# A twelve-stage decoder on one core: three-part score banks in the quantised cross attention, and a first attention on absorbed low-rank weights

### What does this kernel compute?

```python
# _L0_attn_ref: 16 heads of 128, of which 64 channels take the rotary turn
q_lat = x @ Wq_down                                    # 128 channels
q_nope, q_pe = q_lat @ Wq_up, q_lat @ Wq_rope          # 16 x 64 each
kv_lat = x @ Wkv_down                                  # 64 channels
k_nope, k_pe = kv_lat @ Wk_up, x @ Wk_rope             # 16 x 64 each
v = kv_lat @ Wv_up                                     # 16 x 128
q_pe, k_pe = _apply_rope(q_pe), _apply_rope(k_pe)
q, k = concatenate([q_nope, q_pe]), concatenate([k_nope, k_pe])
scores = where(causal, einsum('bhqd,bhkd->bhqk', q, k) * HD ** -0.5, NEG)
out = einsum('bhqk,bhkd->bhqd', softmax(scores), v)
return out @ Wo
```

```python
# _L3_xattn_ref: 16 heads of 16 channels
q = _fq_sym(q * hd ** -0.5, axis=-1)                   # 8-bit, a scale per row and head
k = _fq_sym(k, axis=-1)
v = _fq_sym(v, axis=2)                                 # a scale per column
attn = softmax(einsum('bhqd,bhkd->bhqk', q, k))        # 2048 x 2048 per head
attn = _fq_unsigned(attn, axis=-1)                     # 0..255, row maximum is 255
return einsum('bhqk,bhkd->bhqd', attn, v) @ Wp + bp
```

### Which lines change?

In the first attention `wk_up` is multiplied into `wq_up` once (`absorbed`), so that scores are taken between a latent query of 64 channels plus 64 turned ones and the latent key itself; `wv_up` is multiplied into `wo` once (`value_out`), so that the weighted sum is taken over the 64 latent channels. Scores and weighted values are computed as 64 by 64 blocks of one sequence and head. The tiles overlap in a deeper pipeline with single turns, softmax operations act on all 16 heads at a time, and the row maximum is subtracted on VectorE so that each exponential and tanh is one ScalarE instruction over 1024 elements in place of sixteen over 64.

In the cross attention a head's scores are split into a pair of banks, a third bank and a single one. Pair and third have two places each, the single has one: seven banks in all, and the eighth holds the weighted values beside the output projection. The exponentials go in the order single, pair, third. One transposing DMA moves a whole head of 2048 keys in place of two of 1024; its buffers hold 8 heads of exponentials and 16 of transposed ones, and the values are weighed up to ten heads later.

```diff
 def causal_attention(core, layer):
+    if layer == 0:
+        return latent_attention(core)
...
+def latent_attention(core):
...
+    LOWER, UPPER = slice(0, SEQ), slice(SEQ, P)
+    HALVES = (LOWER, UPPER)
+        absorbed, value_out = st.sb("absorbed", [QR, NP, 2, LAT]), st.sb("value_out", [P, NP, D])
+        q_lat, kv_lat, kv_rows = st.sb("q_lat", [QR, P]), st.sb("kv_lat", [P, P]), st.sb("kv_rows", [P, 2, 2, LAT])
+        qT, kT = st.sb("qT", [P, 2, NP, P]), st.sb("kT", [P, 2, NP, P])
...
+        area_a, area_b, area_c = core.lower[:, :WIDE], core.lower[:, WIDE:], core.upper[:, :WIDE]
+        small, y = core.upper[:, 2 * BANK:3 * BANK], core.upper[:, 3 * BANK:3 * BANK + D]
+        q_lat_psum, kv_lat_psum, kv_rows_psum = small[:, :P], small[:, P:2 * P], small[:, 2 * P:3 * P]
...
+                def absorb():
+                    pe.wait_ge(up_loaded, 32)
+                    for n in range(NP):
+                        for odd, rows in enumerate(HALVES):
+                            last = nc.tensor.matmul(area_a[:, odd * BANK + n * LAT:odd * BANK + (n + 1) * LAT], wq_up_T[rows, n, :],
+                                                    wk_up_T[rows, n, :], start=True, stop=True)
+                    last.then_inc(absorbed_made, 1)
+                def join_value_out(half):
+                    for n in range(NP // 2):
+                        for odd, rows in enumerate(HALVES):
+                            h = 2 * (half * NP // 2 + n) + odd
+                            last = nc.tensor.matmul(area_c[rows, n * D:(n + 1) * D], wv_up_T[:, h, :], wo[:, h, :],
+                                                    start=True, stop=True)
+                    last.then_inc(value_out_made, 1)
+                def turn(i, parity, at):
+                    if has(at, -1):
+                        pe.wait_ge(p_ready, i)
+                        if has(at, 0):
+                            pe.wait_ge(k_rot_part_ready, i + 1)
+                        for n in range(NP):
+                            last = nc.tensor.transpose(area_a[:, n * P:(n + 1) * P], flat(s[:, 2 * n:2 * n + 2, :]), core.ident[:])
+                        last.then_inc(pT_made, 1)
+                    if has(at, 0):
+                        pe.wait_ge(k_rot_part_ready, i + 1)
+                        pe.wait_ge(k_lat_part_ready, i + 1)
+                        if has(at, -2):
+                            pe.wait_ge(o_ready, i - 1)
+                        if at == 0:
+                            pe.wait_ge(value_out_ready, 1)
+                        for h in range(H):
+                            for seq in HALVES:
+                                last = nc.tensor.matmul(area_c[seq, h * SEQ:(h + 1) * SEQ], qT[:, h % 2, h // 2, seq],
+                                                        kT[:, h % 2, h // 2, seq], start=True, stop=True)
+                        last.then_inc(s_made, 1)
+                    if has(at, 1):
+                        pe.wait_ge(q_turned, i + 2)
+                        if at is not None and at < 0:
+                            pe.wait_ge(k_rope_loaded, 16)
+                        for b in range(2):
+                            for c in range(DC):
+                                last = nc.tensor.matmul(area_b[:, b * BANK:(b + 1) * BANK], xT[:, c, :],
+                                                        wk_rope[:, c, b * BANK:(b + 1) * BANK], start=c == 0, stop=c == DC - 1)
+                        last.then_inc(k_made, 1)
+                    if has(at, 2):
+                        pe.wait_ge(xc_ready, i + 3)
+                        if has(at, 1):
+                            pe.wait_ge(lat_ready, i + 2)
+                        for c in range(DC):
+                            last = nc.tensor.transpose(small[:, c * P:(c + 1) * P], xc[:, c * P:(c + 1) * P], core.ident[:])
+                        last.then_inc(xT_made, 1)
+                    if has(at, 1):
+                        if has(at, -1):
+                            pe.wait_ge(pT_ready, i)
+                            pe.wait_ge(s_taken, i + 1)
+                        if at is not None and at < 0:
+                            pe.wait_ge(absorbed_ready, 1)
+                        for n in range(NP):
+                            last = nc.tensor.matmul(area_a[:, n * P:(n + 1) * P], absorbed[:, n].rearrange("p two l -> p (two l)"),
+                                                    q_lat[:], start=True, stop=True)
+                        last.then_inc(q_lat_part_made, 1)
+                    if has(at, -1):
+                        if not has(at, 1):
+                            pe.wait_ge(pT_ready, i)
+                            if has(at, 0):
+                                pe.wait_ge(s_taken, i + 1)
+                        for turn_ in range(2):
+                            for odd, rows in enumerate(HALVES):
+                                seq = (odd + turn_) % 2
+                                last = nc.tensor.matmul(per_head(area_c[rows, seq * BANK:(seq + 1) * BANK], NP),
+                                                        kv_rows[rows, 1 - parity, seq, :], pT[rows, :, HALVES[seq]],
+                                                        start=True, stop=True)
+                        last.then_inc(o_made, 1)
+                    if at == 0:
+                        pe.wait_ge(value_out_ready, 1)
+                        pe.wait_ge(s_taken, 1)
+                        join_value_out(1)
+                    if has(at, 2):
+                        pe.wait_ge(xT_ready, i + 3)
+                    if has(at, 2):
+                        if at is not None and at == -2:
+                            pe.wait_ge(down_loaded, 32)
+                        for c in range(DC):
+                            nc.tensor.matmul(q_lat_psum, wq_down[:, c, :], xT[:, c, :], start=c == 0, stop=c == DC - 1)
+                        for c in range(DC):
+                            last = nc.tensor.matmul(kv_lat_psum, wkv_down[:, c, :], xT[:, c, :], start=c == 0, stop=c == DC - 1)
+                    if has(at, 1):
+                        for seq in range(2):
+                            for rows in HALVES:
+                                last = nc.tensor.matmul(kv_rows_psum[rows, seq * LAT:(seq + 1) * LAT], kv_lat[LOWER, HALVES[seq]],
+                                                        core.ident[LOWER, LOWER], start=True, stop=True)
+                    if has(at, 1) or has(at, 2):
+                        last.then_inc(lat_made, 1)
+                    if at == -2:
+                        absorb()
+                    if has(at, 1):
+                        pe.wait_ge(q_ready, i + 2)
+                        pe.wait_ge(k_turned, i + 2)
+                        for n in range(NP):
+                            last = nc.tensor.transpose(area_b[:, n * P:(n + 1) * P], flat(q_rot[:, 2 * n:2 * n + 2, :]), core.ident[:])
+                        last.then_inc(q_rot_part_made, 1)
+                        pe.wait_ge(k_ready, i + 2)
+                        pe.wait_ge(q_lat_part_ready, i + 2)
+                        for n in range(NP):
+                            last = nc.tensor.transpose(area_a[:, n * P:(n + 1) * P], flat(k_rot[:, 2 * n:2 * n + 2, :]), core.ident[:])
+                        last.then_inc(k_rot_part_made, 1)
+                    if at == -1:
+                        pe.wait_ge(value_loaded, 32)
+                        join_value_out(0)
+                    if has(at, -1):
+                        pe.wait_ge(o_ready, i)
+                        if has(at, -2):
+                            pe.wait_ge(norm.y_taken, i - 1)
+                        if at == 1 or at is None:
+                            pe.wait_ge(value_out_ready, 2)
+                        for n in range(NP):
+                            last = nc.tensor.matmul(y, oT[:, n, :], value_out[:, n, :], start=n == 0, stop=n == NP - 1)
+                        last.then_inc(y_made, 1)
+                    if has(at, 2):
+                        pe.wait_ge(lat_ready, i + 3)
+                        if has(at, 1):
+                            pe.wait_ge(q_rot_part_ready, i + 2)
+                        if at == -2:
+                            pe.wait_ge(q_rope_loaded, 16)
+                        for b in range(2):
+                            last = nc.tensor.matmul(area_b[:, b * BANK:(b + 1) * BANK], q_lat[:], wq_rope[:, b * BANK:(b + 1) * BANK],
+                                                    start=True, stop=True)
+                        last.then_inc(q_made, 1)
...
+                    if has(at, 1):
+                        dve.wait_ge(q_made, i + 2)
+                        rope(q_rot, q_sin, q_turned)
+                    if has(at, 0):
+                        dve.wait_ge(s_made, i + 1)
+                        nc.vector.tensor_tensor(s[:], per_head(area_c, H), over_heads(mask[:], H), ALU.add).then_inc(s_taken, 1)
+                        dve.drain()
```

(156 more changed lines are left out.)

303 lines of the change are left out of this document (196 added, 107 removed).

### What does the profiler show before the change?

One profiled execution on the slowest core, in us unless ns is written; L12 is line 12 of the kernel. 1 busy time (PEld: TensorE's weight loads), 2 busy tenths in 40 slices (PEclk: granted clock), 3 DMA queues, 4 the chain that ended last, 5 costly groups with the idle time before them and its releaser, 6 DMA issues. The chain is left out here.

```text
span 6352.9 us, 70519 instructions
## 1 busy us (share of the span) xinstructions
PE 4739.2 (75%) x24587; PEld 2885.0 (45%) x24610; DVE 3625.7 (57%) x6167; ACT 2133.7 (34%) x3894; POOL 818.7 (13%) x810
## 2 busy tenths in 40 slices
PE   7888675459999996645699986765556566679998
PEld 4656453126666664433465554443112111135555
DVE  4555476756666665668556654457666666632222
ACT  3344354213232332232233331223555555531110
POOL 1111100013222221100222221000000000000000
PEclk9888787579999998867899998987555555569999
DMA  1000001010000000000100000000555565520000
GB/s 47 0 0 0 19 0 28 0 68 0 0 0 0 0 0 25 7 22 0 54 0 0 0 0 25 7 9 15 116 116 114 114 116 115 117 65 20 20 20 13
DMA packets 580155, 202.33 MB, mean 32 GB/s; under 512 B 546385, under 2 KB 571473, under 8 KB 576802
## 3 DMA queue, kind: packets, MB, share of 16 engines
q1 hardware_dynamic: 579970, 200.03, 13.9%
HBM read 63.64 MB, written 2.10 MB: 10 GB/s over the span
## 5 line engine op out<-in xcount | busy, mean ns | idle before, releaser
L2326 PE MATMUL psum<-l3x_kT,l3x_q_now 64*128 64x512 bf16 x1024 | 526.6, 617 | 429.6 <-ACT l3x_e L2385 414.1
L2432 DVE TENSOR_REDUCE l3x_top<-psum 128x1 f32<-128x1024 f32 x512 | 623.2, 1220 | 371.2 <-PE psum L2326 361.2
L2385 ACT ACTIVATE l3x_e<-psum,l3x_bias,l3x_ps_now 128x1024 int16<-128x1024 f32 x512 | 612.1, 1199 | 552.7 <-DVE l3x_bias L2441 552.7
L2341 PEld LDWEIGHTS psum<-l3x_v_int,l3x_pT 128*128 128x128 f16 x4096 | 144.8, 106 | 375.6 <-issue 370.4
L2326 PEld LDWEIGHTS psum<-l3x_kT,l3x_q_now 64*128 64x128 bf16 x1024 | 65.1, 106 | 529.2 <-ACT l3x_e L2385 497.9
L2670 DVE TENSOR_TENSOR l3f_h<-psum,l3f_sg 128x512 f32<-128x512 f32 x128 | 88.5, 692 | 351.3 <-PE psum L2563 351.0
L2603 ACT ACTIVATE l3f_sg<-psum 128x512 f32<-128x512 f32 x128 | 76.4, 597 | 562.0 <-PE psum L2563 562.0
L2563 PE MATMUL psum<-l3f_xT,l3f_gate_w 128*128 128x512 f32 x512 | 242.6, 596 | 2.5 <-DVE l3f_h L2670 1.8
L2563 PE MATMUL psum<-l3f_xT,l3f_up_w 128*128 128x512 f32 x512 | 241.1, 593 | 0.0
L2575 PE MATMUL psum<-l3f_down_w,l3f_h 128*128 128x256 f32 x1024 | 225.6, 379 | 0.0
L2575 PEld LDWEIGHTS psum<-l3f_down_w,l3f_h 128*128 128x128 f32 x1024 | 194.6, 190 | 38.4 <-issue 13.4
(11 more groups left out here) (608 smaller groups left out, 10822.7 us busy)
## 6 DMA issues: line engine op xcount, KB each, us to landing
l3x_pT<-l3x_e SPq DMA_TRANSPOSE x512, 2.8
l3f_gate_w<-in_l3f_gate SPq DMA_DIRECT2D x8, 512.0 KB, 3.7
l3f_up_w<-in_l3f_up SPq DMA_DIRECT2D x8, 512.0 KB, 4.6
l3f_down_w<-in_l3f_down SPq DMA_DIRECT2D x8, 512.0 KB, 5.7
X<-in_x SPq DMA_DIRECT2D x1, 2048.0 KB, 8.2
l0a_wo<-in_L_attn_Wo SPq DMA_DIRECT2D x1, 2048.0 KB, 13.5
l0s_ctxT<-in_ctxT SPq DMA_DIRECT2D x1, 2048.0 KB, 10.3
l0f_w<-in_l0f_w SPq DMA_DIRECT2D x1, 2048.0 KB, 16.9
```

What stands on the lines that cost most here:

```text
L2326: last = nc.tensor.matmul(slot(third, n)[:, b * BANK:(b + 1) * BANK], q_now[rows, h // 2, :], kT[rows, h // 2, i * KC + b * BANK:i * KC + ...
L2341: last = nc.tensor.matmul(out[:, h * HD:(h + 1) * HD], pT[:, n % BUFS, j, :], v_int[:, i * CT + j, h * HD:(h + 1) * HD], start=i == 0 and ...
L2385: nc.scalar.activation(e[:, n % BUFS, :], slot(third, n), ACT.Exp, bias=bias[:, h:h + 1], scale=ps_now[:, h:h + 1], accum_out=total2[:, th ...
L2432: nc.vector.tensor_reduce(top2[:, n // CH, n % CH:n % CH + 1], slot(third, n), X_AXIS, ALU.max)
```

### What were the times without the change?

| | |
|---|---|
| time, median of 3 | 6359.33 us (6356.16 to 6362.41) |
| profiled execution: its own time, span | 6354.72 us, 6352.9 us |
| TensorE (PE) busy, granted clock over the span | 4739.2 us (75%), 0.803 |
| VectorE (DVE) busy | 3625.7 us (57%) |
| ScalarE (ACT) busy | 2133.7 us (34%) |
| GpSimd (POOL) busy | 818.7 us (13%) |

### What did the forecast say?

The prediction took a score-to-exponential loop to bound the cross attention and TensorE the first attention, with the other ten stages unchanged: 6359 - 260 - 200 = about 5900 us, 8 times in 10 between 5790 and 6030.

### What happened to the run time?

New time over old: 0.8897, so faster.

The changed kernel takes 5656.61 us (median of 4, 5654.77 to 5659.13) against 6357.74 us (6354.47 to 6362.41): a ratio of 0.8897, with a 95% interval of 0.8882 to 0.8912.

The account below looks back on a forecast made before the run.

Parts of the forecast that it names:

- the two mechanisms: Cross attention bound by a loop over too few score banks, which more banks loosen; first attention bound by TensorE, whose work falls.
- The cross attention's term: Cross attention: doubled pair and third loosen the loop; a head goes from 4.4 to 3.4 us, about 260 us saved.
- case of a slower kernel: Both stages fail: first attention's TensorE at 1.2 GHz costs 60 us, transposes at 4.9 us a head 110; about 6530 us; chance 0.03.
- the first attention's term: First attention: TensorE's 35.5 us per tile falls to 24, a turn from 38.5 to 26; about 200 us saved.
- The factor 0.675: First attention: TensorE's streamed columns per tile, counted from the code, fall from about 21,200 to 14,300.
- The way to a slower kernel: First attention: TensorE falls to 1.2 GHz, 21 us of columns at full clock become 42, costing 60 us.

### Why the predicted saving was too small

**The direction and the two mechanisms were right.** The forecast was 5900 us, with 260 us saved in the cross attention and 200 in the first attention; measured were 5656.6 us, 701 less than before. The kernel got faster in the two stages that were named, and nothing was given back elsewhere: between the two stages the traces have 3702 us before and 3703 after, and 732 behind them both times. With the new first attention alone the kernel took 5973.3 us in one run, against 6359.4.

**The main cause of the outcome** is twofold. The first attention gives 374 us of it by the traces and 386 by the run with it alone. One of its turns (the time from tile to tile) went from 43.4 to 19.0 us, because its TensorE work fell and what is left runs nearly without waits at the upper clock. The cross attention gives the other 327 or 317 us. A head went from 4.57 to 3.28 us, because scores of the next head can be made while the exponentials of this one run: VectorE waited 361 us for scores in the stage before and waits 26 after.

**The cross attention's term, 260 us, was a little small.** It was said that a head goes from 4.4 us to 3.4, bound by VectorE's work. It went from 4.57 to 3.28. The 4.4 lies under the whole stage, whose window of 1184 us gives 4.6 for each of 256 heads; only single stretches are so short (4.29 us for one head, 4.5 over 45 transposes). VectorE is busy 2.95 us of a head (756.35 / 256), not 3.1, with 0.33 us of idle time beside it. The mechanism held: with the new transposes and buffers kept, but the scores in three slots of two banks again, a head took 4.34 us and the kernel 5923.7 us. One whole-head transpose takes SyncE 1.8 us at the median, below the 2.5 that were forecast, and 3.1 at most, below the 4.9 that its case of a slower kernel assumed.

**The step that failed is the first attention's term, 200 us, where it was said that 35.5 us of TensorE work times 0.675 gives 24 us, and a turn 26 against 38.5.** In the sum the old turn was 4.9 us too short and the new one 7.0 too long, and 16 times 11.9 is 190 us of saving that was not seen. It has three faults.

- The turn before was 43.4 us, not 38.5. The window was closed at 677 us, just behind the last transposes of an input (667.0), while the last tile of this two-tile pipeline left the stage at 745. That hid nearly 70 us.
- The 35.5 us were not work at one speed. The granted clock was 0.85 because TensorE stood 5.7 us a turn (520 - 451.27 in twelve turns) waiting for VectorE and GpSimd, and ran at the lower level behind these waits. I scaled this busy time by columns as if the change could not touch its speed. The prediction's own case of a slower kernel had the new work as 21 us at full clock; the sum kept 24. It also left 2 us of waits in a turn, where 0.4 are left. When eight idle-time matmuls a turn kept TensorE busy in the old kernel, its clock went to 1.00, sixteen query transposes from 3.62 us to 1.91, and the kernel got 34 us faster with more work in it. When the new kernel was made to wait 5.9 us a turn, its clock fell from 1.00 to 0.87, the same work kept TensorE busy 20.0 us a turn in place of 18.6, and it took 5767.6 us.
- Matmuls whose weights are 64 columns wide, half the width of the array, were counted as if they ran one after another. The 32 scores of a tile take 2.09 us, where their 2048 streamed columns one after another would take 3.4, an estimate (1024 columns with 128 wide weights take 1.72 from start to start); with their order changed so that neighbours use the same half of the array, they took 3.77 and the turn went from 19.0 to 20.6 us. The values, 1.93 us against the 3.4 of their 2048 columns, were also cheaper, whatever the order; why is open.

From these runs the 24.4 us by which a turn got shorter can be divided. The old work at full clock is estimated at 32.7 us: the old kernel with the added matmuls was busy 506.85 of 520 us, so 39.7 of its 40.7 us per turn, less about 7.0 for the added ones. The new one is busy 18.6. So about 14 us are less work, 5 are the half-speed stretches (37.6 us busy before, less 32.7), and 5.3 are waits (5.7 before, 0.4 after). The factor 0.675 itself was fair: 32.7 times 0.675 is 22.1, and less 2.8 for the cheaper scores and values 19.3, near the 18.6 measured. About 10 of the 24 us came from closing the waits, in idle time and in speed; of these the forecast had 1 us (waits of 3 us before, 38.5 less 35.5, and of 2 after) and nothing for the speed.

**Joining sixteen small ScalarE instructions into one mattered less than it looks**: with the exponential and the tanh of each head alone again, the kernel took 5673.2 us, 17 us more: the step grew by 2.6 us a tile, the turn only by 1.0, since TensorE had other work for the rest.

**The way to a slower kernel** that was named, a lower clock in the first attention, is a real one, but in the runs of this stage it came only with long waits: at the clock of 1.00 the changed kernel has none over 0.3 us in its steady turns.

**The range and the slower case** don't all follow from their terms. A head of 3.2 us and a turn of 23 give the low end of 5790 us, but 3.9 and 31 give about 6100 and not 6030. In the case of a slower kernel 4.9 us a head against 4.4 costs 128 us over 256 heads, and 110 were put. Neither changes the outcome, which lies under the low end.

### What carries over to other kernels?

Before a stage's TensorE time is scaled by the work that a change removes, divide it into work at the upper clock, stretches at the lower one and waits; equal groups of matmuls with unequal times show the middle one. Here a change that closed the waits gained twice, about 5 us a turn in idle time and 5 in speed. Measure a pipelined stage from its first output to its last, not by its inputs, and when a loop through PSUM binds, ask how many banks each link holds before asking which engine is slow.

### What did the runs show of the hardware?

- In the kernel before, extra matmuls that nobody reads, put where TensorE waited 2.7 and 2.0 us, raised the granted clock from 0.85 to 1.00: some 7 us more work a turn, 2.6 us less time (43.4 to 40.7).
- One wait of 1.2 us per 20.0 us turn left the clock at 1.00; one of 5.9 us per 25.9 us turn brought 0.87, with the work behind it slower (eight transposes 1.75 us in place of 1.04).
- In the cross attention the clock stays at 0.50 with TensorE busy 60% as with 82% (702.42 of 1171 us, 692.09 of 848). What would raise it there was not tried.
- 64-element ScalarE instructions follow each other every 0.146 us without a bias operand (the changed kernel with its exponentials one head at a time), and every 0.24 us with one of 128 by 1 (the kernel before). The operand alone was not varied.
- Float32 matmuls of 64 by 64 weights over 512 columns took 1.93 us for four, where two of those with 64 by 128 weights took 1.98, both at a granted clock of 1.00. The 1.93 stayed in two orders.
